# Attention scores in fp32 by 32-row strips in place of bf16 parts, in a decoder layer on 8 cores

**Profiler page.** The page is one execution under the profiler, slowest core; times in us unless marked ns, Lnnn a source line. Parts: engine busy times, 40 slices in busy tenths (PEclk is TensorE's granted clock), DMA queues, the critical chain, the costliest instruction groups (busy, mean ns, idle before and its releaser), DMA issues.

```text
span 72.6 us, 1703 instructions; the slowest of 8 cores (70.4 to 72.6 us)
## 1 busy us (share of the span) xinstructions
PE 66.4 (92%) x590; PEld 36.9 (51%) x590; DVE 52.7 (73%) x171; ACT 42.0 (58%) x109; POOL 30.4 (42%) x50
## 2 busy tenths in 40 slices
PE   2993999999999999999999999999989999999960
PEld 0321345658843334535565765565753544755750
DVE  3939996679967866684775489698889998996410
ACT  3319602754584687296536687778449665514563
POOL 7975153023981369920079930303003447272000
DMA  0977840077322133200000000000000000010102
GB/s 0 214 120 215 294 159 9 0 189 207 97 56 61 37 94 83 62 9 0 0 0 9 0 0 0 0 0 9 0 0 0 0 5 0 5 36 0 36 14 67
DMA packets 4969, 3.78 MB, mean 52 GB/s; under 512 B 1856, under 2 KB 4416, under 8 KB 4960
## 3 DMA queue, kind: packets, MB, share of 16 engines
q1 hardware_dynamic: 4752, 3.54, 18.9%
q0 software_dynamic: 64, 0.07, 0.4%
q10 hardware_dynamic: 144, 0.07, 0.3%
HBM read 1.83 MB, written 0.26 MB: 29 GB/s over the span
## 4 chain that ended last, share of the span: by engine, by line
PE 74%; ACT 6%; DVE 5%; DMA 5%; issue 2%; POOL 2%; ACTq 2%; SPq 1%; DVEq 0%
PE bank L1254 16%; DMA EARLY_SB<-early 5%; PE pair L1345 5%; PE bank L1367 4%; PE bank L1402 4%; PE pair L1349 3%; PE bank L1371 3%; PE bank L1461 3%; PE bank L1481 3%; PE bank L1383 3%; PE bank L1479 2%; ACTq L70 2%; ACT L635 2%; DVE NM L950 2%; PE bank L1473 2%
## 5 line engine op out<-in xcount | busy, mean ns | idle before, releaser
L1254 PE MATMUL bank<-filler 128*128 128x512 bf16 x65 | 21.6, 444 | 1.4 <-POOL filler L340 1.4
L345 POOL TENSOR_TENSOR RS<-VE,neg_half 128x1 f32<-128x1 f32 x12 | 7.0, 580 | 17.8 <-DVE VE L838 17.7
L950 DVE TENSOR_REDUCE NM<-pair 128x8 f32<-128x1024 f32 x8 | 9.8, 1224 | 3.9 <-PE pair L1349 3.8
L606 ACT ACTIVATE PT<-bank 128x512 f32<-128x512 f32 x16 | 8.8, 594 | 4.3 <-PE bank L1383 4.3
L1254 PEld LDWEIGHTS bank<-filler 128*128 128x128 bf16 x65 | 7.3, 115 | 7.5 <-issue 4.1
L1345 PE MATMUL pair<-MB,IB 128*128 128x512 bf16 x16 | 4.8, 381 | 0.3 <-POOL MB L349 0.2
L1367 PE MATMUL bank<-IB,MB 128*128 128x512 bf16 x16 | 4.8, 381 | 0.0
L427 POOL TENSOR_TENSOR HQ<-q_h_norm,q_h_minus_scale 128x352 f32<-128x352 f32 x3 | 2.8, 930 | 3.8 <-DVE q_h_norm L1017 3.8
L406 POOL TENSOR_TENSOR q_w_sum<-q_w_norm,q_w_magic 128x384 f32<-128x384 f32 x2 | 1.8, 916 | 5.9 <-DVE q_w_magic L915 5.9
L1349 PEld LDWEIGHTS pair<-KS,QS 64*128 64x128 bf16 x64 | 1.8, 94 | 3.4 <-issue 3.4
L1371 PEld LDWEIGHTS bank<-QS,KS 64*128 64x128 bf16 x64 | 1.8, 94 | 3.4 <-issue 3.4
(11 more groups left out here) (193 smaller groups left out, 162.3 us busy)
## 6 DMA issues: line engine op xcount, KB each, us to landing
KS<-KPARTS SPq DMA_DIRECT2D x6, 128.0 KB, 2.5
WF<-wf SPq DMA_DIRECT2D x1, 560.0 KB, 8.2
QS<-QPARTS SPq DMA_DIRECT2D x6, 64.0 KB, 2.0
LATE_SB<-late SPq DMA_DIRECT2D x1, 329.5 KB, 7.2
QS<-QPARTS SPq DMA_DIRECT2D x10, 32.0 KB, 2.1
CTXT<-ctx_t SPq DMA_DIRECT2D x1, 256.0 KB, 7.3
MI<-mask SPq DMA_DIRECT2D x1, 256.0 KB, 8.4
y<-OUT SPq DMA_DIRECT2D x4, 64.0 KB, 1.6
```

Of the source, the lines that this page charges most:

```text
L345: pool.tensor_tensor(rs[b][:], ve[b][:], neg_half[:], ALU.pow).then_inc(rs_done, 1)
L606: act.activation(PT[b % 2][r][e][:], bank[2 + e][:], ACT.Exp, scale=SCALE).then_inc(exp_done, 1)
L950: dve.tensor_reduce(NM[b][:].rearrange("p (e r j) -> p r e j", e=2, r=2)[:, r], pair[:].rearrange("p e (j k) -> p e j k", j=G), AX_X, ALU. ...
L1254: pe.matmul(spare[:], filler[:, 0:P], filler[:], start=True, stop=True)
```

**Timings so far.**

| | before |
|---|---|
| time, median of 2 runs | 76.45 us (75.95 to 76.96) |
| profiled execution's own time | 74.34 us |
| its span on the slowest core | 72.6 us |
| spans of the eight cores | 70.4 to 72.6 us |
| granted clock, all cores | 1.0 |
| PE busy | 66.4 us (92%), 590 matmul instructions, 65 of them fillers |
| DVE busy | 52.7 us (73%) |
| ACT busy | 42.0 us (58%) |
| POOL busy | 30.4 us (42%) |

**Computes.**

```python
scores = jnp.einsum('bhqd,bhkd->bhqk', qh, kh) / np.sqrt(DK)
scores = jnp.where(mask[:, None, :, :] == 0, NEG, scores)
attn = jax.nn.softmax(scores, axis=-1)
out = jnp.einsum('bhqk,bhkd->bhqd', attn, vh)
...
x = x + _L0_attn_ref(_layernorm(x, axis=-1), ...)     # a long convolution, done as a scan
x = x + _L0_xattn_ref(_layernorm(x, axis=-1), ctx_1024, ctx_1024, mask_BxSxS2_ik1, ...)
x = x + _L0_ffn_ref(_layernorm(x, axis=-1), ...)      # silu(gate) * up, then down; every operand
                                                      # quantised to fp4 in blocks of 16
```

**Change tried.** Queries and keys stay fp32. Queries and keys are projected by four matmuls of 32 columns into four strips of 32 rows, so that strip i holds the four heads i, i+4, i+8 and i+12. One operand of a score matmul is a strip as it lies (`QN`, `KN`); the other is spread block-diagonally into `K4` or `Q4` by four DMAs (GpSimd does it for the first batch's queries), so that one fp32 matmul of 32 rows and 512 columns gives four heads. A call of `score` or `score_T` has two such matmuls, on two strips. The masks are added by 64-row tiles, in two turns of two matmuls of 256 columns per half; the key-side orientation needs transposed masks (`turn_masks`). The maxima are turned per half batch (`turn_max(b, r)`). The biases of queries and keys come by a DMA of their own. The banks, and the orders of calls on all engines, are new; fillers go from 65 to 25. Batch 0's gate and up matmuls now stand ahead of the last scores.

```diff
-Q_PARTS = (0, 0, 0, 1, 1, 2)
-K_PARTS = (0, 1, 2, 0, 1, 0)
-PAIRS = len(Q_PARTS)
-Q_GATHERS = ((0, 1), (1, 2), (2, B))
-HL = H // 2
-TILE = P // 2
-MROWS = 2
+STRIP = P // G
+MAX_PARTS = 2
...
-        QPARTS = sb("QPARTS", [P, 3, B * S], BF16)
-        KPARTS = sb("KPARTS", [P, 3, B * S], BF16)
-        QS = sb("QS", [P, HL, B * S], BF16)
-        KS = sb("KS", [P, HL, B * S], BF16)
-        BQK = sb("BQK", [P, 2])
-        WQ = sb("WQ", [P, D])
+        QN = sb("QN", [P, B * S])
+        KN = sb("KN", [P, B * S])
+        Q4 = sb("Q4", [P, B, G, S])
+        K4 = sb("K4", [P, B, G, S])
         VZ = sb("VZ", [P, B, H, 32])
         MB = sb("MB", [P, B * S], BF16)
+        MBT = sb("MBT", [P, B * S], BF16)
         NM = each("NM", [P, H])
-        MS = sb("MS", [P, B, 2, G, H], BF16)
+        MS = sb("MS", [P, B, G, STRIP], BF16)
...
-            def gather_k(c):
-
-                part = K_PARTS[c]
-                sp.wait_ge(ks_clear, 1)
-                sp.wait_ge((kp1_ready, kp2_ready, kp3_ready)[part], 1)
-                sp.dma_start(KS[c:P:DK, :, :], KPARTS[:, part, :]).then_inc(ks_in, 16)
-
-            def gather_q(n, c):
-
-                part, (first, end) = Q_PARTS[c], Q_GATHERS[n]
-                cols = slice(first * S, end * S)
-                sp.wait_ge(qs_clear, 1)
-                sp.wait_ge((qp1_ready, qp2_ready, qp3_ready)[part], n + 1)
-                sp.dma_start(QS[c:P:DK, :, cols], QPARTS[:, part, cols]).then_inc(qs_in[n], 16)
+            def load_wo(r):
+
+                load(WO[half(r), :],
+                     late.rearrange("(j r n) c -> r j n c", j=G, r=2)[r, :, :, 3 * D:4 * D + 3], wo_in)
+
+            def spread_k(j):
+
+                sp.wait_ge(k4_clear, 1)
+                sp.wait_ge(kn_ready, 1)
+                sp.dma_start(K4[j:P:G, :, j, :], KN[j:P:G, :].rearrange("p (b s) -> p b s", b=B)).then_inc(k4_in, 16)
+
+            def spread_q(b, j):
+
+                sp.wait_ge(q4_clear, 1)
+                sp.wait_ge(qn_ready, b + 1)
+                sp.dma_start(Q4[j:P:G, b, j, :], QN[j:P:G, row(b)]).then_inc(q4_in[b - 1], 16)
...
+            load_wo(0)
             load(WF[:], wf, wf_in)
-            load(MI[:], mask, mask_in)
-            gather_k(0)
-            gather_k(3)
-            gather_k(5)
-            gather_k(1)
-            gather_k(4)
-            gather_k(2)
-            gather_q(0, 0)
-            gather_q(0, 1)
-            gather_q(0, 3)
-            gather_q(0, 5)
-            gather_q(1, 0)
-            gather_q(1, 1)
-            gather_q(1, 2)
-            gather_q(1, 3)
-            gather_q(1, 4)
-            gather_q(1, 5)
-            gather_q(2, 0)
-            gather_q(2, 1)
-            gather_q(2, 2)
-            gather_q(2, 3)
-            gather_q(2, 4)
-            gather_q(2, 5)
+            load_wo(1)
+            spread_k(0)
+            spread_k(1)
+            spread_k(2)
+            spread_k(3)
...
-            def gather_q0(c):
-
-                part = Q_PARTS[c]
-                pool.wait_ge(qs_clear, 1)
-                pool.wait_ge((qp1_ready, qp2_ready, qp3_ready)[part], 1)
-                pool.dma_start(QS[c:P:DK, :, row(0)], QPARTS[:, part, row(0)]).then_inc(qs_in_pool, 16)
+                pool.memset(Q4[:, 1:B], 0.0).then_inc(q4_clear, 1)
+
+            def spread_first_q():
+
+                pool.wait_ge(qn_ready, 1)
+                pool.wait_ge(sel_ready, 1)
+                pool.tensor_tensor(Q4[:, 0], QN[:, row(0)].unsqueeze(1).broadcast_to([P, G, S]),
+                                   SEL[:].unsqueeze(2).broadcast_to([P, G, S]), ALU.mult).then_inc(q4_first, 1)
...
             def keys():
                 act.wait_ge(k_done, 1)
-                act.wait_ge(bias_ready, 1)
-                act.activation(KPARTS[:, 0, :], k_ps, ACT.Identity, bias=bk).then_inc(kp1_ready, 1)
+                act.wait_ge(bias_in, 16)
+                act.activation(KN[:], k_ps, ACT.Identity, bias=bk).then_inc(kn_ready, 1)
...
-            def third_q(n):
-                act.wait_ge(q_less, 2 * n + 2)
-                act.activation(QPARTS[:, 2, batches(*Q_GATHERS[n])], q_ps[n], ACT.Identity, bias=bq).then_inc(qp3_ready, 1)
+            def take_q(b):
+                act.wait_ge(q_done, b + 1)
+                act.activation(QN[:, row(b)], q_ps[b], ACT.Identity, bias=bq).then_inc(qn_ready, 1)
...
-            def by_half(dst, w, src):
-
-                for e in range(2):
-                    mm = pe.matmul(dst[half(e), :], w[:, e:P:2], src, start=True, stop=True)
+            def by_strip(dst, w, src):
+
+                for i in range(G):
+                    mm = pe.matmul(dst[strip(i), :], w[:, i:P:G], src, start=True, stop=True,
+                                   skip_group_check=True, tile_position=(0, STRIP * i))
                 return mm
 
-            def order_bias():
-                pe.wait_ge(late_in, 16)
-                by_half(bias_ps, IF, LATE_SB[:, 4 * D:4 * D + 2]).then_inc(bias_done, 1)
-
-            def project_q(n):
-                first, end = Q_GATHERS[n]
-                pe.wait_ge(xt_ready, end)
-                pe.wait_ge(bias_ready, 1)
+            def project_q(b):
+                pe.wait_ge(xt_ready, b + 1)
+                if b % 2 == 1:
+                    pe.wait_ge(qn_ready, b)
+                by_strip(q_ps[b], WT[:, 0, :], XT[:, row(b)]).then_inc(q_done, 1)
...
-            def less_q(n, part):
-
-                pe.wait_ge((qp1_ready, qp2_ready)[part], n + 1)
-                pe.matmul(q_ps[n], minus_IB[:], QPARTS[:, part, batches(*Q_GATHERS[n])], start=False, stop=True,
-                          skip_group_check=True).then_inc(q_less, 1)
-
-            def less_k(part):
-                pe.wait_ge((kp1_ready, kp2_ready)[part], 1)
-                pe.wait_ge(ni_ready, 1)
-                pe.matmul(k_ps, minus_IB[:], KPARTS[:, part, :], start=False, stop=True,
-                          skip_group_check=True).then_inc(k_less, 1)
...
-            def scores(b, r):
-
-                n = 2 * b + r
-                if n == 0:
-                    pe.wait_ge(kp3_ready, 1)
-                    pe.wait_ge(v_ready, 2)
-                    pe.wait_ge(ib_ready, 1)
-                    pe.wait_ge(ks_in, 16 * PAIRS)
+            def by_key(a):
+                return a[:].rearrange("p (j k) -> p j k", j=G)
+
+            def mask_keys(n, turn):
+
+                b = n // 2
+                if turn == 0:
+                    pe.wait_ge(mbt_ready, 1 if b == 0 else 2)
+                    pe.wait_ge(max_done, n)
+                else:
+                    pe.wait_ge(half_keys, n)
+                for e in range(2):
+                    at = half((e + turn) % 2)
+                    mm = pe.matmul(by_key(bank[e])[:, :, at], MBT[at, row(b)],
+                                   IB[at, at].unsqueeze(1).broadcast_to([P // 2, G, P // 2]),
+                                   start=(turn == 0), stop=False, skip_group_check=True)
+                if turn == 0:
+                    mm.then_inc(half_keys, 1)
+
+            def mask_queries(n, turn):
+
+                b = (n - 1) // 2
+                if turn == 0:
+                    if n == 1:
+                        pe.wait_ge(mbt_ready, 2)
+                    else:
+                        pe.wait_ge(exp_done, 2 * (n - 1))
+                else:
+                    pe.wait_ge(half_queries, n)
+                for e in range(2):
+                    at = half((e + turn) % 2)
+                    mm = pe.matmul(by_key(bank[2 + e])[:, :, at], MB[at, row(b)],
+                                   IB[at, at].unsqueeze(1).broadcast_to([P // 2, G, P // 2]),
+                                   start=(turn == 0), stop=False, skip_group_check=True)
+                if turn == 0:
+                    mm.then_inc(half_queries, 1)
+
+            def score(b, r):
+                pe.wait_ge(qn_ready, b + 1)
+                if b == 0 and r == 0:
+                    pe.wait_ge(k4_in, 16 * G)
+                for e in range(2):
+                    at = strip(2 * r + e)
+                    mm = pe.matmul(bank[e][:], QN[at, row(b)], K4[at, b].rearrange("p j k -> p (j k)"),
+                                   start=False, stop=True, skip_group_check=True)
+                mm.then_inc(s_done, 1)
+
+            def score_T(b, r):
+                if b == 0:
+                    pe.wait_ge(q4_first, 1)
+                else:
+                    pe.wait_ge(q4_in[b - 1], 16 * G)
+                for e in range(2):
+                    at = strip(2 * r + e)
+                    pe.matmul(bank[2 + e][:], KN[at, row(b)], Q4[at, b].rearrange("p j q -> p (j q)"),
+                              start=False, stop=False, skip_group_check=True)
+
+            def mask_first():
+
+                pe.wait_ge(kn_ready, 1)
+                pe.wait_ge(v_ready, 2)
+                pe.wait_ge(ib_ready, 1)
+                pe.wait_ge(mb_ready, 1)
+                for e in range(2):
```

(321 more changed lines are left out.)

456 lines of the change are left out of this document (221 added, 235 removed).

**Predicted.** TensorE was taken to bound the score stage, VectorE's block quantisation most of the rest. The stage would end 3 us later, offset by 2.5 to 3 us of tail; near zero with a small gain: 75.7 us, range 73.0 to 79.0 us.

**Effect.** Slower: a run takes 11.7% more time than it did.

The changed kernel takes 83.26 us (median of 11 runs, 82.3 to 83.55) where the kernel before takes 74.49 us (median of 10, 73.92 to 79.96, which include the two of the table above): the ratio is 1.117, 95% interval 1.111 to 1.123. It is slower by 12%.

The account below looks back on a forecast made before the run.

Parts of the forecast that it names:

- the price of the matmul groups on TensorE: Score stage: 0.86 us for an fp32 score call, about 0.25 us for a call's masks.
- TensorE bounds the score stage: From the first mask matmul at 21.67 us to the last weighing's end at 50.31 us, TensorE holds almost every chain piece.
- An fp32 score call takes 0.86 us: Score calls: 512 columns priced from 352 fp32 columns in 0.59 us, two strips side by side, replacing calls of 0.33 us.
- The masks fall to 0.25 us a call: Mask matmuls of the score stage: from 0.43 to 0.54 us down to about 0.25 us a call.
- the net of scores and masks: Score stage: dearer score calls less cheaper masks, 0.3 to 0.45 us for each of 16 calls, about +6 us.
- The first scores start 3.2 us sooner: Ahead of the stage: no parts peeled or rearranged, so first scores start near 18.5 us, -3.2 us.
- Fillers out, -2.6 us; moved work in, +2.7 us: Inside the stage: 12 fillers of 0.22 us go; projections, transposes and batch 0's gate and up matmuls enter.
- The tail is 2.5 to 3 us shorter: After the stage: batch 0's and part of batch 1's feed-forward work on VectorE is already done, saving 2.5 to 3 us.
- The strongest way to the other side: Score stage: fp32 strips run serially, up to 0.86 us on each of 16 calls, near 86 us, or clock falls; slower overall 0.28.
- The milder form named behind it: Score stage: gaps of 0.1 us each between the more finely cut calls, giving about 78 us.
- the missing fillers and the clock: Start, an experiment's rival: they are the main cause; restoring fillers cuts over 4 us, to under 79 us; no chance given.

**Why the prediction was wrong.**

The cause of the slowdown is TensorE's time in the 16 score calls. A call of eight 64-row bf16 matmuls took 0.33 us; its fp32 successor, two matmuls of 32 rows and 512 columns side by side, takes 1.06 us. That is 16 times 0.73 us, 11.7 us, in a stage that TensorE bounds, and the other parts of the change nearly balance each other in it (less waiting and fewer fillers against work moved in): the stage grew from 28.6 to 40.9 us, and the time from 74.5 to 83.3 us. Two experiments bear this out from both sides. The kernel before with 0.75 us of fillers behind 15 of its score calls rose by 8 to 10 us. The changed kernel with score calls of one bf16 pass, plus enough zeros to hold the clock, so 0.65 us a call, fell from 83.0 to 77.7 us; on two cores whose stages start at the same moment the saving is 5.5 us. A call of 0.33 us at the full clock was never held over the stage, so that all of the 11.7 us would come back is not shown.

The step of the prediction that failed is the price of the matmul groups on TensorE, 0.86 us for a score call and 0.25 us for a call's masks, where 1.06 and 0.43 us were measured. These two make 0.38 us a call, 6.1 us over 16 calls. The stage was forecast at 34.7 us, from 18.5 to 53.2 us, and was 40.9 us long, 6.2 us more.

Step by step, as the prediction put it:

- *TensorE bounds the score stage.* Right in the main. 0.75 us of fillers behind 15 score calls of the kernel before, 11 us, brought 8 to 10 us at the end. Between 22.6 and 26.3 us, though, 3.7 us of the stage were waits for VectorE and GpSimd.
- *An fp32 score call takes 0.86 us.* Wrong by 0.20 us, 3.2 us in all. The columns were priced well: two passes of 0.43 us make 0.85 us, and the two strips do run side by side, else the call would be near 1.9 us. The rest is what it costs to enter another tile shape: about 0.1 us when the array leaves the shape before, and about 0.1 us in which the first of the two passes lasts longer than the second (0.69 against 0.59 us by their records). I put the latter down to the fp32 weights, whose load starts only with that pass; no run tests it. The row that I priced from, fp32 matmuls of 352 columns and full height, can't show either. The kernel before did show it elsewhere: its score call took 0.33 us where eight matmuls, two at a time, need 0.21 us of columns. The Trainium skill says it in "TensorEngine Tiling (Array Packing)", section Tiling Modes: changing the tiling mode, not merely the tile, drains TensorE. The trace agrees: a score call in strips that followed the subtraction of the maxima, in strips too, took 0.91 us, and 1.06 us behind matmuls of another shape.
- *The masks fall to 0.25 us a call.* Wrong, and the second half of the error: two turns of 0.22 us make 0.43 us, about what the full masks took, because each turn has 0.11 us of columns and as much again for changing shape. With the masks put back to 128 rows the changed kernel took 83.8 us, against 83.0 to 83.3 us. Here 0.2 us a call, about 3 us, of forecast saving wasn't there. So the net of scores and masks, forecast at +6 us, was close to +11 us over the 16 calls. The sum itself was off too: 0.86 less 0.33 us, less the 0.18 to 0.29 us of the masks, is 0.24 to 0.35 us a call and 4 to 6 us in all, not 0.3 to 0.45 and 6 us.
- *The first scores start 3.2 us sooner.* Half right: 1.7 us on the slowest core. The keys do need no parts; but with 11 fillers instead of 20 ahead of the key projection the granted clock was 0.50 from 10 to 14 us, and that projection took 1.87 us. With 20 again it took 1.02 us, and on some cores the stage then started at 16.5 us. These are the stretches of the changed kernel's slowest core (stretch, its length, busy us of each engine with instructions, granted clock, DMA share, GB/s), and the key projection in its chain:

```profile
10.00:14.00 4.00, 3.83 (x16) 1.98 (x17) 2.02 (x8) 1.50 (x4) 1.54 (x3) 0.50 0.05 16
14.00:18.00 4.00, 3.85 (x25) 2.42 (x25) 2.90 (x13) 0.89 (x4) 1.91 (x3) 0.73 0.23 66
```

```profile
11.37 1.87 PE pair L1272 x8
```

- *Fillers out, -2.6 us; moved work in, +2.7 us.* The fillers of the chain were 1.9 us, the work moved in about 4.9 us. That the two terms still came out near zero is luck: what evened them out were 3.8 us of waits for other engines in the first part of the stage before, which I hadn't counted and which the change does remove.
- *The tail is 2.5 to 3 us shorter.* Right in kind, 1.4 us in size. That VectorE sets the pace there fits the changed kernel, where its pieces are 13.8 of the tail's 20.9 us on the chain; on the chain of the kernel before the tail has TensorE and ScalarE pieces alone, 4.8 us of fillers among them.
- *The strongest way to the other side: strips one after the other, or a fallen clock.* Neither happened in the stage. The milder form named behind it, gaps of 0.1 us between more finely cut calls, was the right mechanism at less than half its size: it was put at 78 us, 2.3 us over the forecast. There are two gaps of 0.1 us in a score call and one in each of the two mask turns, 16 x 0.4 = 6.4 us. (Strips one after the other, 16 x 0.86 us on top of 75.7 us, would make 89.5 us, not the 86 us given.)

The range ended at 79 us because both prices were taken from columns alone. The forecast also started from 76.45 us, the median of two runs of the kernel before; ten gave 74.49 us, so that against this base 75.7 us was no gain but +1.6%. A rival that the experiments settled: that the missing fillers and the clock made it slow. With the fillers ahead of the key projection put back, the kernel took 83.5 us, and in the changed kernel's stage the clock reads full throughout.

**What to carry to other kernels.**

On this evidence, price a short matmul group by its columns plus about 0.1 us for each change of tile shape, and 0.2 us where fp32 weights enter a new shape; here two turns of 256 columns in another shape saved under 1 us in all over 15 turns of 512. An fp32 matmul takes four times the columns' time of a bf16 one (0.85 us against 0.21 us for 512 here), so giving up bf16 parts costs time where TensorE bounds the stage, as here: ask that before counting the copies and transfers that it removes. And before a matmul stage is made shorter, look at what keeps it supplied: with score calls of 0.33 us and nothing put beside them the clock fell to half, and the kernel took 88.3 us, more than the 83.3 us with calls of 1.06 us.

**What the runs showed of the hardware beyond that.**

- With score calls of 0.33 us and no padding, the granted clock fell to 0.50, half of the full clock, 1.2 in place of 2.4 GHz, before 30 us, behind stretches in which TensorE was busy 2.95 of 4 us and then 3.91 of 4 us. On the slowest core it stayed there through 66 us although the records show TensorE busy 4.00 of every 4 us from 30 us on, for the most part with 32-row, 64-row and 32-column tiles. One 128-row matmul of zeros ahead of each score call (two for the first batch), with the fillers at the start, held it at 1.00. A full row of busy time is no proof that the clock will come back.
- The granted clock can read 1.00 while TensorE runs at half speed. With the fillers at the start put back, core 1 shows 1.00 from 6 to 14 us, yet the six fillers behind its first transpose took 2.56 us, 0.43 us each, twice the 0.22 us of one at the full clock. On its slowest core the kernel before has the same six fillers at 2.56 us (the line below) and a clock of 1.00 throughout, and in the second profile of the changed kernel the key projection took 1.87 us at a recorded 1.00. The duration of a known matmul is the better sign.

```profile
7.39 2.56 PE bank L1254 x6
```

- The first of the two passes of an fp32 matmul in a new tile shape takes 0.1 us longer: the changed kernel's 1.06 us per call is 0.85 us of columns and about 0.2 us around them, and this was the same in every score call that follows another shape. The records of its `score` matmuls run from 587 to 692 ns, the first pass the longer one:

```profile
L1345 PE MATMUL pair<-K,QN x32: 587/640/692, 20.3 to 52.1; 32*128 32x512 f32 x32
```
